# Graph network of four residual layers: last biases added by accumulating DMAs in DRAM, first one-hots and first weights prepared in another order and place

### What does this kernel compute?

```python
def _gat(x, src, dst, W, a_src, a_dst, b, heads, d_out, concat):
    h = (x @ W).reshape(N, heads, d_out)
    as_n = jnp.einsum('nhd,hd->nh', h, a_src); ad_n = jnp.einsum('nhd,hd->nh', h, a_dst)
    e = jax.nn.leaky_relu(as_n[src] + ad_n[dst], 0.2)
    ex = jnp.exp(e - segment_max(e, dst)[dst])
    alpha = ex / (segment_sum(ex, dst)[dst] + 1e-16)
    out = segment_sum(alpha[:, :, None] * h[src], dst)
    return (out.reshape(N, heads * d_out) if concat else out.mean(axis=1)) + b

def _gcn(x, src, dst, W, b):
    norm = rsqrt(deg)[src] * rsqrt(deg)[dst]
    return segment_sum((x @ W)[src] * norm[:, None], dst) + b

x = _layernorm(x + _gat(elu(_gat(x, L0_W1, L0_b1, heads=4, d_out=512)), L0_W2, L0_b2, heads=1))
x = _layernorm(x + _gcn(x, L1_W, L1_b))
x = _layernorm(x + _gat(relu(_gat(x, L2_W1, L2_b1)), L2_W2, L2_b2))
x = _layernorm(x + _gcn(relu(_gcn(x, L3_W1, L3_b1)), L3_W2, L3_b2))
```

### What does the change do?

The last biases no longer pass through GpSimd's arithmetic. A copy of x goes to `x0_dram`, and `L0_b2` is added to all its rows by an accumulating DMA; `y0` to `y2` in DRAM are filled with the next layer's bias one stage ahead, and the normalised blocks are added to them by accumulating stores. DVE then waits for the loaded residual itself. In `graph`, GpSimd's constants come in another order, and the first ten one-hots are made before the check of the edge order and its parameters. The first head's weights get a place of their own (`first_w1`, over `ys_hi` and `ys_lo`), are loaded in block 6 of `graph`, and DVE makes their low part in place of GpSimd.

```diff
# SyncE
+                    if b == KD:
+                        sp.dma_start(first_w1[:].rearrange("p (k f) -> p k f", f=HID),
+                                     L0_W1[:, 0:HID].rearrange("(k p) f -> p k f", p=128)).then_inc(w1_ld, 16)
...
             def head_scores():
-                sp.wait_ge(dinv_ready, 1)
-                load_w1(START, 0)
                 sp.wait_ge(wa8_mm, W1T_STEPS)
...
-                res = x_blocks if layer == 0 else y_dram[layer - 1]
-                hold(sp, res_ready, 2 * n["c2"])
-                last_bias = (L0_b2, L1_b, L2_b2, L3_b2)[layer]
-                sp.dma_start(bias_row[:], last_bias.rearrange("(a f) -> a f", a=1).broadcast_to([P, D])
-                             ).then_inc(bias_in, 16)
+                sp.wait_ge(x0_ready, 16)
+                res = x0_dram if layer == 0 else y_dram[layer - 1]
# GpSimd
-            def head_scores():
-                for r in range(2):
-                    pool.wait_ge(sum_added[r], ZEROED)
-                    pool.wait_ge(stored[r], 16)
-                split_w1(0)
...
+            def rows_of(bias):
+                return bias.rearrange("(t p f) -> t p f", t=1, p=1).broadcast_to([T, P, D])
+
+            def fill(layer):
+                pool.dma_start(y_dram[layer], rows_of((L1_b, L2_b2, L3_b2)[layer])).then_inc(y_filled, 16)
+
             def across(n, kind, fb, act, bias, following, eps):
+                if isinstance(following[1], int) and following[1] == HEADS - 1:
+                    pool.dma_start(x0_dram, x_blocks).then_inc(x0_in, 16)
+                    for r in range(2):
+                        pool.wait_ge(stored[r], 16)
+                    fill(0)
...
+                if isinstance(following[1], int) and following[1] == HEADS - 1:
+                    pool.wait_ge(x0_in, 16)
+                    pool.dma_start(x0_dram, rows_of(L0_b2), accum_op=ALU.add).then_inc(x0_ready, 16)
 
             def along(n, kind, layer, following, eps):
                 dest = out_blocks if layer == 3 else y_dram[layer]
-
-                def residual(c):
-                    for r in range(2):
-                        pool.wait_ge(bias_in, 16 * (layer + 1))
-                        pool.wait_ge(res_in[r], 16 * (n["c2"] + c + 1))
-                        nc.gpsimd.tensor_tensor(ev[:P, 2 + r, :], ev[:P, 2 + r, :], bias_row[:],
-                                                ALU.add).then_inc(res_ready, 1)
 
                 def store(c):
                     for r in range(2):
                         pool.wait_ge(y_ready, 2 * (n["c2"] + c) + r + 1 + 1)
-                        pool.dma_start(dest[ds(2 * c + r, 1)].rearrange("t p f -> (t p) f"), ev[:P, r, :]
-                                       ).then_inc(stored[r], 16)
-
-                residual(0)
+                        to = dest[ds(2 * c + r, 1)].rearrange("t p f -> (t p) f")
+                        if layer == 3:
+                            pool.dma_start(to, ev[:P, r, :]).then_inc(stored[r], 16)
+                        else:
+                            pool.dma_start(to, ev[:P, r, :], accum_op=ALU.add).then_inc(stored[r], 16)
+
+                if layer < 3:
+                    pool.wait_ge(y_filled, 16 * (layer + 1))
                 for s in range(T):
                     hook_weights(n, following, s)
-                with pool.Fori(1, NC2) as c:
-                    store(c - 1)
-                    residual(c)
-                store(NC2 - 1)
+                if layer < 2:
+                    fill(layer + 1)
+                with pool.Fori(0, NC2) as c:
+                    store(c)
# ScalarE
             def head_scores():
                 act.wait_ge(w1t_mm, W1T_STEPS)
-                split_w1(0)
+                split_w1(0, first_w1)
+                act.wait_ge(w1_low, W1_PIECES)
# DVE
+                def first_one_hots():
+                    for g in range(2):
+                        dve.wait_ge(oh_used, g * OH + 1)
+                        ...
+                first_one_hots()
                 dve.wait_ge(bad_summed, 1)
...
+            def head_scores():
+                for k in range(W1_PIECES):
+                    cols = slice(k * KD * HID // W1_PIECES, (k + 1) * KD * HID // W1_PIECES)
+                    dve.wait_ge(w1_high, k + 1)
+                    nc.vector.tensor_tensor(w1[1][:, cols], first_w1[:, cols], w1[0][:, cols].bitcast(F32),
+                                            ALU.subtract).then_inc(w1_low, 1)
...
-                        dve.wait_ge(res_ready, b + 1)
+                        dve.wait_ge(res_in[r], 16 * (n["c2"] + c + 1))
# TensorE: in block 0 the parameters are read after the first ten one-hots, not ahead of them
                 def block(b, r, later, i):
                     before, after = w1t_steps(b)
+                    done = count[0] * b if later else 0
                     for k in range(OH):
-                        add(b, r, k, k, k == 0)
+                        add(done, r, k, k, k == 0)
...
                     if before is not None:
                         w1_blocks(before)
...
                     turn(r, 0, 6)
+                    if not later:
+                        pe.wait_ge(par_ready, 1)
+                        turns.append(pe.value_load(params[0:1, 1:2], min_val=WIN // TURN - 1, max_val=ECP // TURN - 1))
+                        count.append(pe.value_load(params[0:1, 3:4], min_val=WIN, max_val=ECP))
+                        pe.wait_ge(loops_set, 4)
```

More of the change, by code:

```diff
@@ L96, in build @@
     y_dram = [nc.dram_tensor(f"y{n}_dram", (T, P, D), F32, kind="Internal").ap() for n in range(3)]
+    x0_dram = nc.dram_tensor("x0_dram", (T, P, D), F32, kind="Internal").ap()
     x_blocks = x.rearrange("(t p) f -> t p f", p=P)
@@ L119, in build @@
         XT = at("XT", [128, KD, N], F32)
+        ys_at = place[0]
         ys_hi = at("ys_hi", [128, 2, KD, P], F32R)
@@ L142, in build @@
         bias_at = place[0]
-        bias_row = at("bias_row", [P, D], F32)
+        place[0] += 320
         a_at = place[0]
@@ L206, in build @@
         mask_in = [at(f"mask_in{i}", [P, N], BF16, offset=tb_at + 2528 * (i + 1)) for i in range(2)]
-        g = [h_at]
+        first_w1 = at("first_w1", [128, KD * HID], F32, offset=ys_at)
+        g = [(ys_at + KD * HID * 4 + 31) // 32 * 32]
         def graph(name, shape, dt):
@@ L240, in build @@
         ps = ctx.enter_context(nc.psum_tensor("ps", [128, 8, 512], F32))
-        edges_in, graph_const, graph_step = sem("edges_in"), sem("graph_const"), sem("graph_step")
+        edges_in, graph_const, graph_step, loops_set = sem("edges_in"), sem("graph_const"), sem("graph_step"), sem("loops_set")
         edges_flt, edges_turned, edges_col = sem("edges_flt"), sem("edges_turned"), sem("edges_col")
@@ L283, in build @@
         b_in = sem("b_in")
-        agg2_mm, agg2_read, res_in, res_ready = sem("agg2_mm"), sem("agg2_read"), [sem(f"res_in{i}") for i in range(2)], sem("res_ready")
-        bias_in, var_ready, std_ready, ln_step = sem("bias_in"), sem("var_ready"), sem("std_ready"), sem("ln_step")
+        agg2_mm, agg2_read, res_in = sem("agg2_mm"), sem("agg2_read"), [sem(f"res_in{i}") for i in range(2)]
+        x0_in, x0_ready, y_filled, var_ready, std_ready, ln_step = sem("x0_in"), sem("x0_ready"), sem("y_filled"), sem("var_ready"), sem("std_ready"), sem("ln_step")
         stored = [sem(f"stored{i}") for i in range(2)]
@@ L708, in graph @@
                 nc.gpsimd.memset(ones[:], 1.0).then_inc(graph_step, 1)
[L709 to L712, removed]
+                pool.wait_ge(graph_step, 2)
                 nc.gpsimd.affine_select(out=ident[:], in_=ident[:], compare_op=ALU.not_equal, fill=1.0, base=0,
                                         pattern=[[-1, 128]], channel_multiplier=1).then_inc(graph_const, 1)
-                nc.gpsimd.memset(zeros[:], 0.0).then_inc(graph_const, 1)
-                nc.gpsimd.affine_select(out=loops[:], in_=loops[:], compare_op=ALU.not_equal, fill=1.0, base=SHIFT,
-                                        pattern=[[-1, SHIFT + N + 2]], channel_multiplier=1).then_inc(graph_const, 1)
                 nc.gpsimd.iota(iota_i[:], pattern=[[1, N]], base=0, channel_multiplier=0).then_inc(graph_const, 1)
@@ L723, in graph @@
                                channel_multiplier=0).then_inc(graph_const, 1)
-                pool.wait_ge(graph_const, 2)
+                nc.gpsimd.memset(oh_src[:, :, N:N + 2], 1.0).then_inc(loops_set, 1)
+                nc.gpsimd.memset(far_col[:], FAR).then_inc(loops_set, 1)
+                nc.gpsimd.memset(loops[:], 0.0).then_inc(loops_set, 1)
+                nc.gpsimd.memset(zeros[:], 0.0).then_inc(graph_step, 1)
+                pool.wait_ge(loops_set, 3)
+                nc.gpsimd.affine_select(out=loops[:], in_=loops[:], compare_op=ALU.not_equal, fill=1.0, base=SHIFT,
+                                        pattern=[[-1, SHIFT + N + 2]], channel_multiplier=1).then_inc(loops_set, 1)
+                pool.wait_ge(graph_step, 3)
```

(60 more changed lines are left out.)

### What does the profiler show before the change?

The page is one execution under the profiler, slowest core; times in us unless marked ns, Lnnn a source line. Parts: engine busy times, 40 slices in busy tenths (PEclk is TensorE's granted clock), DMA queues, the critical chain, the costliest instruction groups (busy, mean ns, idle before and its releaser), DMA issues. The chain is left out here.

```text
span 2208.2 us, 33159 instructions
## 1 busy us (share of the span) xinstructions
PE 1878.8 (85%) x9863; PEld 1714.9 (78%) x9863; DVE 1316.6 (60%) x2240; ACT 772.2 (35%) x1466; POOL 463.9 (21%) x369
## 2 busy tenths in 40 slices
PE   6997879788968896889279898997899998899985
PEld 5884669767966796789278897787797898898985
DVE  5883588639754975496567527545743477343244
ACT  1333246234513452354244323323322344233221
POOL 2001043205220522142431103202410121020012
PEclk9998989898989998999689998999999999999998
DMA  5422122511251134113432212311101222110022
GB/s 163 139 62 63 63 62 62 113 41 47 70 106 33 49 79 95 41 46 90 113 103 77 71 52 88 125 56 51 47 23 34 71 86 74 52 50 27 27 83 95
DMA packets 106889, 156.20 MB, mean 71 GB/s; under 512 B 46553, under 2 KB 69245, under 8 KB 106017
## 3 DMA queue, kind: packets, MB, share of 16 engines
q1 hardware_dynamic: 96865, 119.61, 17.6%
q0 software_dynamic: 9920, 35.34, 7.7%
HBM read 113.34 MB, written 41.58 MB: 70 GB/s over the span
## 5 line engine op out<-in xcount | busy, mean ns | idle before, releaser
L1877 PE MATMUL ps<-p_hi,h_hi 125*128 125x418 f32 x840 | 293.6, 378 | 93.3 <-DVE p_lo L1423 53.0
L1814 PE MATMUL ps<-w_hi,ys_hi 128*125 128x384 f32 (+1 forms) x840 | 304.7, 363 | 26.2 <-ACT ys_hi L954 13.1
L1814 PE MATMUL ps<-w_lo,ys_hi 128*125 128x384 f32 (+1 forms) x840 | 302.0, 360 | 0.0
L1814 PE MATMUL ps<-w_hi,ys_lo 128*125 128x384 f32 (+1 forms) x840 | 301.8, 359 | 0.0
L1877 PE MATMUL ps<-p_hi,h_lo 125*128 125x418 f32 x840 | 283.7, 367 | 0.0
L1944 PE MATMUL ps<-h_hi,p_hi 125*125 125x384 f32 (+1 forms) x800 | 204.5, 358 | 61.6 <-DVE p_lo L1423 55.3
L1877 PEld LDWEIGHTS ps<-p_hi,h_hi 125*128 125x128 f32 x840 | 166.8, 199 | 113.1 <-DVE p_lo L1423 59.2
L1877 PE MATMUL ps<-p_lo,h_hi 125*128 125x418 f32 x660 | 243.7, 369 | 0.0
L1025 ACT ACTIVATE tb<-tb,s 125x418 f32<-125x418 f32 (+1 forms) x250 | 144.7, 587 | 223.4 <-DVE tb L1409 222.9
L1409 DVE SCALAR_TENSOR_TENSOR tb<-x_row,s,y_row 125x418 f32<-125x418 f32 (+3 forms) x250 | 195.6, 789 | 27.8 <-ACT y_row L946 17.9
L1416 DVE SCALAR_TENSOR_TENSOR tb<-tb,c_in 125x418 f32<-125x418 f32 (+1 forms) x250 | 183.1, 732 | 47.5 <-ACT tb L1025 38.2
(11 more groups left out here) (170 smaller groups left out, 3159.7 us busy)
## 6 DMA issues: line engine op xcount, KB each, us to landing
c_in<-counts_dram SPq DMA_DIRECT2D x180, 102.1 KB
mask_in<-masks_dram SPq DMA_DIRECT2D x60, 305.2 KB
ws<-in_L_gnn_W_dram SPq DMA_DIRECT2D x46, 384.0 KB, 3.3
heads_dram<-add POOLq DMA_DIRECT2D x40, 375.0 KB, 5.0
c_in<-counts_dram SPq DMA_DIRECT2D x200, 61.0 KB
y_dram<-ev POOLq DMA_DIRECT2D x30, 375.0 KB, 4.4
ev<-y_dram SPq DMA_DIRECT2D x30, 375.0 KB
ev<-in_x_dram SPq DMA_DIRECT2D x20, 375.0 KB
```

The lines of the kernel that those rows point to most:

```text
L1814: last = pe.matmul(ps[:P, product_bank(r, with_rows) + j, 0:bw], (ys_hi, ys_lo)[a][:, r, k, :], w[b][:, o:o + bw], start=(k == 0 and m == ...
L1877: last = pe.matmul(ps[:, first_bank(fb, c) + f, 0:TW], h_view((h_hi, h_lo)[a], width)[:, s, f * 128:(f + 1) * 128], (p_hi, p_lo)[b][:, s % ...
```

### What were the times without the change?

| what | value |
|---|---|
| median of 3 runs | 2215.64 us (2202.49 to 2216.89) |
| the profiled execution's own time | 2209.93 us |
| its span | 2208.2 us, granted clock 0.934 |
| PE (TensorE) busy | 1878.8 us, 85% |
| DVE busy | 1316.6 us, 60% |
| ACT busy | 772.2 us, 35% |
| POOL (GpSimd) busy | 463.9 us, 21% |
| DMA queue of GpSimd (q0, software) | 35.34 MB, 7.7% of the 16 engines' span |

### What happened to the run time?

Run time went up by 1.6%.

| | before | after |
|---|---|---|
| median time (four runs each) | 2212.88 us | 2244.64 us |
| ratio, 95% interval | | 1.0155 (1.0125 to 1.0185): slower |
| span of the profiled execution | 2208.2 us | 2239.4 us |
| granted clock, mean | 0.934 | 0.924 |

A forecast was written before the change was run, and what follows sets the result against it. TensorE, busy for 85% of the span, was taken as the bound, so only its waits counted. Minus 7 (weights), 0 (one-hots), minus 4 (additions) and plus 2 (new DMAs) gave minus 9: 2206 us, from 2191 to 2220.

The forecast's parts named there:

- the price of the new DMAs: Copy of x, its bias and three fills, 3.75 MB each, on GpSimd's queue beside long stages: plus 2 us.
- The step on the queue: Last head: bias added to x0 goes ahead of accumulating stores; TensorE waits 25 us, time 2231 us; slower by over 1%: 0.07.
- The step on the loads of counts: Loads of counts meet the new DMAs, above all in layer 1, where tiles are short: plus 2 us.
- The first weights: End of graph stage: weights some 90 us sooner, low part on DVE, end TensorE's 7.30 us wait: minus 7 us.
- The sooner one-hots: Block 0 of graph: TensorE still waits for the rows of W1 until the same landing, so count 0.
- GpSimd's additions: 40 residual additions hold DVE up about 1 us per overlap; TensorE sees it at stage starts and some chunk ends: minus 4 us.

### Why was the prediction wrong?

The prediction was 2206 us, and gave a change of under 1% a chance of 0.82; the kernel took 2244.64 us. It put the price of the new DMAs at 2 us, and they cost 66.

**The main cause.** The change adds DMAs of 3.75 MB where other DMAs that TensorE depends on are queued behind them or run beside them. Three stretches make the loss: 30.7 us in the last head's `product_sum`, 13.8 us in the first 19 of the 50 tiles of `along` in layer 0 (by chunks, in the second of its five), and 21.9 us in those of layer 1, 66.4 us together, from which the gains elsewhere take back about half. With two fills moved beside the product of layer 1, and the bias DMA on x0 left out, the kernel took 2183.5 us, 1.5% under the kernel before: 61 us less than after.

**The step on the queue: named, and judged the unlikely side.** The prediction said that TensorE would wait 25 us if the bias DMA on x0 went ahead of the last head's accumulating stores on the same queue, and gave slower times a chance of 0.07. Just that happened, with a wait of 28.7 us: the DMA went out at 995.8 us and landed 47.0 us later (50 had been worked out), the first store landed 2.8 us behind it and 36.0 us after its own issue, and both buffers were full. Even so the time of that case, 2231 us, was 14 us short, by the second step below. The diff already showed the order: the DMA is issued at the end of `across`, and the stores are the next thing on that queue. The slack was guessed where it could have been read: `product_sum` took 43.9 us for ten blocks, 4.4 us each, so two buffers and two sets of banks hide four blocks, some 18 us, and the DMA had 41 us still to run when the stage began (1001.7 to 1042.8). With the bias DMA issued in the graph stage, `product_sum` took 44.3 us again; with the same bytes written from SyncE's queue beside the stores, 48.2 us. It was the order in the queue, and only a little the shared engines; how little is not settled, as the DMA from SyncE's queue only wrote, where the bias DMA also reads and adds.

The Trainium skill, "DMA: Bandwidth & Descriptors", section "Queues, rings and completion order", says that on each DMA engine descriptors are consumed in ring order, and that an engine takes turns between its queues packet by packet, a packet there being a group of descriptors. The stores' 36.0 and 36.5 us behind the DMA and 10.9 us at most beside it agree with both. The same page, section "SWDGE vs HWDGE vs iDMA", allows accumulation only from GpSimd's queue; no run here shows that limit.

**The step on the loads of counts: right mechanism, size wrong by far.** The prediction saw that the fills would meet the loads of counts, above all in layer 1, and put 2 us on it. It measured 13.8 + 21.9 = 35.7 us. After the fill of layer 1 went out, at 1363.28 us, ScalarE waited 19.42 us for one tile of counts; the ring of five tiles covers some 8 us in layer 1, where ten tiles took 15.6 us. By its place in the order, the load of that tile was issued at 1365.88 us and took 18 us to land; one of SyncE's issues behind it took 9.38 us, where such an issue takes 0.27 us otherwise. With the fills issued in the graph stage the two stretches of 19 tiles took 46.1 and 42.4 us again (59.8 and 63.5 in the kernel after), with the accumulating stores unchanged. The packets of the trace show how thoroughly the loads lost: counted by their start, in steps of 5 us on the DMA records' own clock, which reads 10.5 us more than the timelines, in layer 1 of the kernel after,

```
from    fill, packets of 6144 B   counts, packets of 500 B
1370      0                       625
1375    106                         0
1380    134                        12
1385    132                        54
1390    144                        76
```

A load of counts is 125 packets; the 625 of the first row are the five loads ahead of the fill. Whether small packets lose by their size, in turns with large ones, or by the bytes, stays open: with the fills cut into pieces of 512 bytes the packets came out at 4096 bytes.

**The first weights: right.** Minus 7 was forecast for TensorE's wait of 7.30 us before the third score chunk. The wait is gone, and the first product begins 8.5 us sooner. The weights were loaded 67 us sooner (issued at 128.7 and not at 195.7 us) where some 90 had been counted on, which was still enough.

**The sooner one-hots: right.** No gain was forecast, since TensorE waits for the rows of W1 after five of them. The rows landed at 23.38 us (23.13 before), and the wait grew from 2.10 to 6.00 us.

**GpSimd's additions: right mechanism, too small.** Minus 4 was forecast. The other 31 tiles of `along` became 10.4 us shorter in layer 0 and 11.1 us in layer 2. The forecast looked at one overlap of 1 us, and let the ring absorb the rest; but the two additions of a chunk come right behind its LayerNorm, when DVE has to catch up on the tiles. The timeline of the kernel before, in layer 0, shows one such place:

```profile
1159.07 3.64 POOL L799 TENSOR_TENSOR ev<-ev,bias_row 125x768 f32<-125x768 f32 x2
...
1160.12 2.88 DVE L1416 SCALAR_TENSOR_TENSOR tb<-tb,c_in 125x250 f32<-125x250 f32 x1 [1.36 <-DMA c_in<-counts_dram]
```

Beside both additions one operation on a tile took 2.88 us, where it takes 0.41. With the additions gone, TensorE's waits for `p_lo` in the 31 tiles of layer 0 went from 10.2 to 3.7 us, and its busy time there from 76.1 to 71.9 us, as the granted clock of that stretch rose from 0.96 to 1.00. With scratch additions of 640 columns put back behind each chunk's stores, in a kernel with the new DMAs in the graph stage, each ten tiles grew by 1.5 us and the wait went from 3.8 to 7.6 us, at a granted clock of 1.00 still. So the additions account for a good part; the other part was not isolated. The Trainium skill, "SBUF — State Buffer", section "SBUF: two separate sides", says that a DVE operation with two inputs in SBUF and a GpSimd operation that reads SBUF exclude each other for a whole instruction; the 2.88 us above, which end 0.3 us after the second addition, agree.

**What stays open.** The other 31 tiles of layer 1 grew by 6.0 us. They stayed long with the fills beside the product of layer 1 (16.8, 18.5 and 18.4 us for the first three tens, 15.3, 15.8 and 15.6 before), so fills that run beside them are not the cause; the accumulating stores, which land after 6.7 us at the median where plain ones took 4.4, are a candidate that was not tried. The 7.9 us that the heads gained lie mostly in the `product_sum` of the second and third head (68.4 and 68.3 to 63.9 and 63.7 us). With the bias DMA in the graph stage that of the first head took 67.8 us, where it took 64.2 both before and after, and the others 64.1 and 64.2. So this looks like scatter rather than a gain.

### What carries over to other kernels?

A DMA without a consumer nearby is not free: ask what stands behind it in its queue, and which small transfers run beside it, and price both by its whole landing time against the buffers that hide it. Moving it to a stage with idle engines helps only if that stage waits for no DMA: in the graph stage, where DMAs feed every block, the same bytes cost 33 and 40 us, beside a long product almost nothing.

### What did the runs show of the hardware?

- An accumulating DMA from DRAM to DRAM is slow: 3.75 MB of bias onto x0 took 40 to 51 us to land, a fill of the same size 27 to 30 in `along` of the kernel after, with no other big DMA ahead of it, a plain copy of x 15 to 20. In the trace a packet of 3072 bytes takes 253 ns at the median on GpSimd's accumulating DMAs and 121 ns in the plain write from SyncE's queue.
- A big DMA on one queue can stop the engine that issues on another: with the copy of x and the bias DMA issued in the graph stage, SyncE stood 41.89 us in one DMA issue while they ran on GpSimd's queue; the same issue takes 3.25 us without them.
- Pieces of 512 bytes in the access pattern came out as packets of 4096 bytes.
